# Expert and router products of a mixer pass: split operands or plain float32

**Profiler page.** The page is one execution under the profiler, slowest core; times in us unless marked ns, Lnnn a source line. Parts: engine busy times, 40 slices in busy tenths (PEclk is TensorE's granted clock), DMA queues, the critical chain, the costliest instruction groups (busy, mean ns, idle before and its releaser), DMA issues. The chain is left out here.

```text
span 4575.7 us, 119755 instructions
## 1 busy us (share of the span) xinstructions
PE 3859.9 (84%) x30500; PEld 2972.7 (65%) x30500; DVE 3743.1 (82%) x15338; ACT 3346.0 (73%) x10587; POOL 2554.4 (56%) x3212
## 2 busy tenths in 40 slices
PE   5679999999999999999996878578888888888887
PEld 3356767767667677676774777466666666666666
DVE  8868888888888888888887888568777777777787
ACT  7867777777777777777775767357767767667676
POOL 6645555555555555555550000168878888878887
PEclk7679999999999999999997888789999999999999
DMA  8832222222222222222224554301111111111111
GB/s 266 278 104 61 63 63 61 63 63 62 63 62 63 63 61 63 63 62 63 62 63 199 228 217 161 135 29 44 43 45 40 45 46 40 45 44 43 45 41 29
DMA packets 350239, 376.52 MB, mean 82 GB/s; under 512 B 25137, under 2 KB 291121, under 8 KB 348977
## 3 DMA queue, kind: packets, MB, share of 16 engines
q1 hardware_dynamic: 350000, 374.32, 25.3%
HBM read 205.39 MB, written 168.83 MB: 82 GB/s over the span
## 5 line engine op out<-in xcount | busy, mean ns | idle before, releaser
L536 ACT ACTIVATE prob<-score,least 128x256 f32<-128x256 f32 x2048 | 1017.3, 502 | 20.7 <-DVE least L465 20.7
L465 DVE CUSTOM_DVE_ANT_0 score<-psS,bias 128x256 f32<-128x256 f32 x2048 | 722.6, 418 | 30.2 <-issue 19.4
L594 PE MATMUL psT<-ident,prob 128*128 128x128 f32 x4096 | 630.9, 277 | 35.8 <-ACT prob L536 29.6
L1360 ACT ACTIVATE scaled<-psE,gate 128x128 f32<-128x128 f32 x2048 | 555.5, 395 | 61.4 <-PE psE L75 61.0
L73 PE MATMUL psE<-ewh,xh_m 128*128 128x512 f32 x1024 | 448.9, 438 | 172.7 <-DVE acc L1285 101.8
L437 POOL TENSOR_SCALAR v<-mv 128x2 f32<-128x2 f32 x256 | 49.1, 192 | 970.2 <-DVE mv L515 970.2
L594 PEld LDWEIGHTS psT<-ident,prob 128*128 128x128 f32 x4096 | 468.3, 141 | 93.6 <-ACT prob L536 93.1
L1386 ACT ACTIVATE xc<-t,bsc,rsc 128x128 f32<-128x128 f32 x512 | 204.1, 481 | 427.3 <-POOL bsc L1141 427.3
L457 DVE COPY probT<-psT 128x512 f32<-128x512 f32 x768 | 503.9, 683 | 5.4 <-PE psT L594 4.5
L1166 POOL TENSOR_TENSOR t2e<-t,out_b 128x512 f32<-128x512 f32 x128 | 161.1, 1280 | 516.3 <-DVE out_b L1215 511.2
L1285 DVE SCALAR_TENSOR_TENSOR acc<-psE,gate,acc 128x128 f32<-128x128 f32 x1536 | 444.6, 342 | 0.0
(11 more groups left out here) (189 smaller groups left out, 11187.4 us busy)
## 6 DMA issues: line engine op xcount, KB each, us to landing
wxb<-wx_scratch SPq DMA_DIRECT2D x4, 8200.0 KB, 29.7
x<-in_x SPq DMA_DIRECT2D x64, 512.0 KB, 4.3
zt_scratch<-zt SPq DMA_DIRECT2D x64, 512.0 KB, 4.6
zT<-zt_scratch SPq DMA_DIRECT2D x256, 128.0 KB, 2.3
x_t<-in_x SPq DMA_DIRECT2D x256, 128.0 KB, 2.2
t_scratch<-t SPq DMA_DIRECT2D x256, 128.0 KB, 1.9
wx_scratch<-wx SPq DMA_DIRECT2D x256, 128.0 KB, 1.8
t1b<-t_scratch SPq DMA_DIRECT2D x64, 512.0 KB, 6.3
```

Of the source, the lines that this page charges most:

```text
L465: last = dve.tensor_tensor_reduce(out=score[b][:, t, n, :], in0=psS[n][:, t * COLS:(t + 1) * COLS], in1=bias[:, t, n, :], scale=1.0, scala ...
L536: last = act.activation(prob[b][:, t, n, :], score[b][:, t, n, :], ACT.Exp, bias=least[b][:, t, n:n + 1], scale=-1.0, accum_out=total[b][: ...
L594: last = pe.transpose(psT[n % 2][:, j * COLS + t * P:j * COLS + (t + 1) * P], prob[b][:, t, n, j * P:(j + 1) * P], ident[:])
L1360: last = act.activation(scaled[t // WID][:, t % WID, e, :], psE[i][:, 1, e * P:(e + 1) * P], ACT.Identity, scale=gate[b][:, t, 4 + e:5 + e])
```

**Timings so far.**

| | before |
|---|---|
| median of three executions | 4582.1 us |
| profiled execution, its own time | 4577.5 us |
| its span | 4575.7 us |
| TensorE matmul busy (PE) | 3859.9 us, 84% |
| VectorE busy (DVE) | 3743.1 us, 82% |
| ScalarE busy (ACT) | 3346.0 us, 73% |
| GpSimd busy (POOL) | 2554.4 us, 56% |
| granted TensorE clock, span's mean | 0.954 |

**Reference program.**

```python
def _L1_ffn_ref(x, router_w, router_b, expert_w, expert_b):   # 128 channels, 8 experts, top 2
    router_probs = jax.nn.softmax(x @ router_w + router_b, axis=-1)
    top_p, top_i = jax.lax.top_k(router_probs, K)
    top_p = top_p / jnp.sum(top_p, axis=-1, keepdims=True)
    expert_out = jnp.einsum('bnd,edc->bnec', x, expert_w) + expert_b
    gathered = jnp.take_along_axis(expert_out, top_i[..., None], axis=2)
    return jnp.einsum('bnk,bnkc->bnc', top_p, gathered)
...
t = t + _L1_ffn_ref(_ln_t(t), ...)
```

**Patch.** The low part `xl` and the split weights are gone. ScalarE copies the transposed tokens from PSUM to `xT` in float32, and each expert product is one float32 matmul of 512 columns. The router's product is one float32 matmul of 16 columns with zeros in the second 8.

```diff
-        rwhl = sb("rwhl", [P, 2, EXPERTS], F32R)
+        rw2 = sb("rw2", [P, 2, EXPERTS])
-        ewh, ewl = sb("ewh", [P, EXPERTS * P], F32R), sb("ewl", [P, EXPERTS * P], F32R)
-        xh = [sb(f"xh_m{u}", [P, TILES, P], F32R) for u in range(2)]
-        xl = [sb(f"xl_m{u}", [P, TILES, P], F32R) for u in range(2)]
+        xT = [sb(f"xT_m{u}", [P, TILES, P]) for u in range(2)]
...
-            dve.tensor_copy(rwhl[:, 0, :], rw[:])
-            dve.tensor_copy(ewh[:], ew[:]).then_inc(fold_v, 1)
-            dve.wait_ge(fold_v, 4)
-            dve.tensor_tensor(rwhl[:, 1, :], rw[:], rwhl[:, 0, :].bitcast(F32), ALU.subtract)
-            dve.tensor_tensor(ewl[:], ew[:], ewh[:].bitcast(F32), ALU.subtract)
+            dve.tensor_copy(rw2[:, 0, :], rw[:])
+            dve.memset(rw2[:, 1, :], 0.0).then_inc(fold_v, 1)
...
                 combine(0)
-                if inside(m + 1, NM):
-                    upto(dve, xh_s, m + 2)
-                    dve.tensor_tensor(xl[a][:].rearrange(flat), psC[:].rearrange("p k n -> p (k n)"),
-                                      xh[a][:].bitcast(F32).rearrange(flat), ALU.subtract).then_inc(xl_s, 1)
                 combine(1)
...
-                        last = act.activation(xh[a][:, i * WID:(i + 1) * WID].rearrange(flat), psC[:, i, :],
+                        last = act.activation(xT[a][:, i * WID:(i + 1) * WID].rearrange(flat), psC[:, i, :],
                                               ACT.Identity)
-                    last.then_inc(xh_s, 1)
+                    last.then_inc(xT_s, 1)
...
-                        split3(pe, psE[i][:, half, :], xh[b][:, t, :], xl[b][:, t, :], ewh[:, ws],
-                               ewl[:, ws]).then_inc(ex_mm, 1)
+                        pe.matmul(psE[i][:, half, :], xT[b][:, t, :], ew[:, ws], start=True, stop=True).then_inc(ex_mm, 1)
...
-                    upto(pe, xl_s, m + 2)
+                    upto(pe, xT_s, m + 2)
                     upto(pe, t3_s, m + 3)
...
-                        w_parts = rwhl[:].rearrange("p i e -> p (i e)")
-                        pe.matmul(out, xh[a][:, t, :], w_parts, start=True, stop=False)
-                        last = pe.matmul(out, xl[a][:, t, :], w_parts, start=False, stop=True)
+                        last = pe.matmul(out, xT[a][:, t, :], rw2[:].rearrange("p i e -> p (i e)"), start=True, stop=True)
...
                     upto(pe, ug_s, m + 4)
-                    upto(pe, xl_s, m + 2)
+                    upto(pe, xT_s, m + 2)
```

More of the change, by code:

```diff
@@ L1065, in mixer_pass @@
         mix_mm, mT_s, we_mm, t3_s = sem("mix_mm"), sem("mT_s"), sem("we_mm"), sem("t3_s")
-        state_s, mve_s, nme_s, ve_s, rse_s, mre_s, bse_s, xe_s, xeT_mm, xh_s, xl_s = (
-            sem(n) for n in ("state_s", "mve_s", "nme_s", "ve_s", "rse_s", "mre_s", "bse_s", "xe_s", "xeT_mm", "xh_sm",
-                             "xl_s"))
+        state_s, mve_s, nme_s, ve_s, rse_s, mre_s, bse_s, xe_s, xeT_mm, xT_s = (
+            sem(n) for n in ("state_s", "mve_s", "nme_s", "ve_s", "rse_s", "mre_s", "bse_s", "xe_s", "xeT_mm", "xT_s"))
         route_mm, route_s, th_s = sem("route_mm"), sem("route_s"), sem("th_s")
```

**After the run.** The kernel needs nearly the same time, 0.39% more.

| | before | after |
|---|---|---|
| median of nine executions | 4585.42 us | 4602.59 us |
| lowest to highest | 4575.38 to 4587.12 | 4594.83 to 4609.64 |
| ratio, 95% interval | | 1.0039 [1.0029, 1.005] |
| profiled execution, span | 4575.7 us | 4598.1 us |
| granted TensorE clock, span's mean | 0.954 | 0.958 |

The kernel is 17 us slower. The forecast was slower by 40 us. The two profiled executions lie 22.4 us apart, 5 us more than the medians; what follows takes those two apart.

A forecast was written before the change was run, and what follows sets the result against it. Nothing saturated: TensorE and VectorE lose time in a ring of waits. TensorE's 0.9 us on the path less 0.3 us gives about +0.6 us a block, times 64 about +40 us: 4,622 us, range 4,590 to 4,695.

The forecast's parts named there:

- TensorE's added work: Mixer pass: sixteen plain expert products add 2.9 us a block; 0.9 us of it, after scaled(3) and before the router, counts.
- The 0.88 us per product: TensorE's expert products: 512 columns plain float32 take about 0.88 us, from 16 records of 256 columns in 3.70 us.
- VectorE's relief: Router on TensorE: its wait for the subtraction's low part goes, 0.3 us a block; most of VectorE's saving is off the path.
- the row's 13.7 us: Profile row before the change: the router's total wait for the low part, taken as 0.3 us a block.
- +0.6 us a block times 64: Mixer pass: 0.9 us of TensorE work less 0.3 us, over 64 blocks, about +40 us.
- The forecast's strongest way to a gain: Mixer blocks: VectorE finishes its pair before TensorE asks, the ring turns on VectorE, 0.6 us less a block, 4,544 us; faster 0.12.

The follow-up runs named there:

- run 52: Not a follow-up run but a verb and a count: the engines run 52 of the pass's 64 blocks in a loop; no change or time belongs to it.

**Why the forecast had the direction and more than twice the size.**

Two words for what follows: the engines run 52 of the pass's 64 blocks in a loop of four blocks a round, "the turn" is its jump back, and a straight block is one without it.

**The cause of the slowdown.** A plain float32 product of 512 columns occupies TensorE for 0.86 us, three split products for 0.70. In a block some five of the sixteen lie on the path that closes it: four of tile pair 1 (the second of a block's four pairs of tiles) and one before them. Away from the loop's turn a block went from 24.03 to 24.46 us. Two opposite terms make that up, each shown by a kernel of its own. With the subtraction on VectorE removed and TensorE's work unchanged, a block took 23.66 us: -0.37. From there to the full change, TensorE's longer products add the other 0.79 (24.46 less 23.66). Single parts fit these two: plain products for pair 1 alone gave 24.32 us (23.66 + 0.66, above VectorE's 24.03), and for the other twelve 24.17 us (24.03 + 0.14). With all sixteen plain, putting the subtraction back left the block at 24.48 us.

**TensorE's added work: +2.9 us a block, of which 0.9 us on the path.** Right in mechanism and nearly in size. The four products of tile pair 1 and one of the two just before the transposes were named; what they add measured 0.79 us. The 0.88 us per product, from the 256-column row, was 0.86. Here the Trainium skill, "FP8 and Floating Point Precision", section TensorE Precision Notes, says that true FP32 takes four passes through the array. If each split product is taken as one pass, an estimate by that page is 4/3 x 0.70 = 0.93 us. The trace differs, with 0.86, and the measured value decides.

**VectorE's relief: 0.3 us a block, from the router's wait for the low part.** The size was a little small (0.37 measured), the place was wrong. The sum also spread the row's 13.7 us over 45 blocks, but the row counts 33 waits: 0.4 us in each straight block and none at a turn. In the straight blocks of before the reduction of the router's logits did not wait for TensorE; VectorE reached it last, through its wait for the high part (1.62 us), the subtraction (1.23) and the gating of pair 1. The wait that an engine shows at the removed operation is not the slack of the path; that was seen only by asking which engine the next shared step waited for.

**The step that failed: +0.6 us a block times 64.** The sum took all 64 blocks as alike and priced the straight ones too high. In the kernels that were compared, a straight block pays 0.43 us (0.79 less 0.37), not 0.6, and one block in four holds the turn, where the change was mostly a gain: 26.8 us became about 26.45 in eight of twelve turns, and about 28.5 in the other four. So 36 straight blocks added 17.7 us, 12 turns 2.2 and the other 15 blocks 8.5: 28.4 where 63 times 0.6 makes 38. Of the rest, 7.5 us are time gained before the first of these blocks, 3.9 of them in unchanged passes, and 1.5 us are added at the end; that gives the 22.4 us between the two traced executions. The last 5 us lie between these two and the medians.

Written out without the loop, the two kernels have blocks of 23.88 and 24.48 us, 0.60 apart, and times 38 us apart, close to the forecast +40. That the 0.60 is met so exactly is partly luck: against the 23.66 us that TensorE's own path took, it is 0.82 us for the products less 0.22 for the relief, where the forecast had 0.9 less 0.3. In the loop the straight block of before is 0.15 us longer (24.03 against 23.88) and that of after is not (24.46 against 24.48). Among the looped kernels only the two in which VectorE closes the straight block show this (24.03 inside the loop and 23.85 outside; with the other twelve products plain 24.17 and 24.01); why was not tested. The block just after a turn stays at +0.62.

The waits of before had shown that a turn is another kind of block: 11 times in 45 blocks VectorE stood still, once before it aggregates the statistics and once inside `combine(0)`, its gating of the first pair of tiles, with "issue" as the cause, which means that it waited for nothing that the profile shows, 35.2 us in all:

```profile
DVE mve L1297 <- issue: 18.3, 11, 1.9
DVE acc L1285 <- issue: 16.9, 11, 1.8
```

VectorE's rows at one turn of before and of after show where the gain comes from:

```profile
3710.86 0.64 DVE L1297 BATCH_NORM_AGGREGATE mve<-state 128x2 f32<-128x6 f32 x8 [1.85 <-issue]
3711.46 0.35 DVE L1285 SCALAR_TENSOR_TENSOR acc<-psE,gate,t 128x128 f32<-128x128 f32 x1
3713.15 0.35 DVE L1285 SCALAR_TENSOR_TENSOR acc<-psE,gate,t 128x128 f32<-128x128 f32 x1 [1.34 <-issue]
```

```profile
3710.06 0.64 DVE L1291 BATCH_NORM_AGGREGATE mve<-state 128x2 f32<-128x6 f32 x8 [1.60 <-issue]
3710.67 0.61 DVE L1279 SCALAR_TENSOR_TENSOR acc<-psE,gate,t 128x128 f32<-128x128 f32 x2
3711.19 0.86 DVE L1279 SCALAR_TENSOR_TENSOR acc<-psE,gate,acc 128x128 f32<-128x128 f32 x3
3712.68 0.87 DVE L1279 SCALAR_TENSOR_TENSOR acc<-psE,gate,acc 128x128 f32<-128x128 f32 x3 [0.63 <-DVE acc L1279]
```

VectorE stops twice at this turn: 3.19 us in before, 2.23 in after. The second stop ends 20.2 to 20.8 us after the reduction in all six looped kernels; what differs is how many of the eight operations of `combine(0)` are done by then. In before it is one and in after five, so seven are left in before and three in after, at 0.26 us each. TensorE needs the result of this `combine(0)` before its next four products, so those started 22.0 us after the reduction in before and 21.0 in after. They then took 0.64 us longer (3.54 against 2.90) and the turn came out 0.37 shorter. Nothing in the change aimed at that: it is where the stop happens to fall in VectorE's code. With the subtraction put back into after, two operations were done before the stop and the products started at 21.8.

The stops go with instruction loads, which the trace has as DMA transfers. Of some twelve transfers of 8 KB in a round of the loop, six start at the turn, in all six looped kernels, between 14.8 and 21.5 us after the reduction; the first two precede the first stop's end and the next two the second's. This is their row for the turn of before (queue, kind: packets, MB, share of 16 engines, 3706 to 3716 us):

```profile
q14 instruction: 6, 0.05, 1.7%
```

In after the second of them started 15.6 us after the reduction at eight turns, and VectorE resumed at 17.7 to 17.9; at the other four it started at 15.9 and VectorE resumed at 18.03. That VectorE waits for these loads is read from such times, not from a wait on record.

**The forecast's strongest way to a gain: VectorE's freed 2.4 us shorten a block by 0.6.** With TensorE's work unchanged the freeing gave 0.37 us in a straight block, about half of the 0.79 that TensorE's longer products add, and the kernel took 20 us less. So the gain was real but too small to turn the sign, except at the turns.

**TensorE's clock at the turn.** Some turns are 1.4 to 2 us longer than the others of the same kernel. There TensorE's granted clock fell from 1.00 to 0.50 (from 2.4 to 1.2 GHz) around the four products of pair 1, and records that otherwise start 0.43 us apart started 0.85 us apart. A turn of after from 3914.40 us on, busy us (records) of PE, PEld, DVE, ACT, POOL, then the clock:

```profile
3914.40:3917.70 3.30, 3.30 (x5) 1.35 (x4) 1.31 (x5) 0.00 (x0) 2.56 (x3) 0.50 0.00 0
```

Of twelve turns in each trace the clock fell in one of before, four of after, nine without the subtraction, nine with the other twelve products plain, eleven with pair 1 plain, and all twelve with the subtraction put back into after; written out, in none. So the total time of each variant holds a share that is the clock's and not the change's, some 2 us a turn in after.

**What stays open.** Which turns meet the low clock. Ahead of the products TensorE has little to do while it waits for VectorE: the first product started 2.3 to 2.4 us after the last transpose at the four turns of after where the clock fell and 1.9 to 2.2 us at the other eight. But in before it was 3.0 to 3.3 us at all twelve turns, and the clock fell at one. The executions of after spread over 15 us; different numbers of such turns would do that, but only one execution of each kernel was traced.

**What to carry to other kernels.**

A loop's turn can cost more than a change inside the body: here about 2.8 us in every fourth block, and the kernel before was 50 us faster written out. So take a block's time apart by its place in the loop before multiplying a gain or loss by the number of blocks, and test a small change in the written-out form too. When an operation is removed, look for what the next shared step waits for; the removed operation's own waits do not give the saving. When an engine seems to pause, read its granted clock in that window before calling it a stop. Compare how often a wait occurs with the number of blocks: 33 waits in 45 blocks meant two kinds of block. And where split operands are made from one, three short products beat one float32 product here (0.70 against 0.86 us), though the engine that made the low part then closed the block.

**What the runs showed of the hardware.**

- A float32 product of 512 columns started 0.86 us before the next, one of 256 columns 0.43 us (two records of 0.216); three split products of 512 columns took 0.70 (at a granted clock of 1.00). At a granted clock of 0.50 the records of the float32 product of 512 columns started 0.85 us apart instead of 0.43. The router's records of 16 columns started 0.11 us apart in plain and in split form: at that width the operand type made no difference.
- At a turn of the loop the granted clock of TensorE fell from 1.00 to 0.50 in 1 to 12 of 12 turns, by the kernel, after a wait of TensorE for VectorE; in the straight blocks between these turns, and in the written-out kernels from 3100 to 4500 us, it stayed at 1.00. Each fall made the four products that met it 1.2 to 2.4 us longer.
- At the turn of the loop VectorE stopped twice, 1.6 to 1.9 us and 0.4 to 2.0 us, and six transfers of 8 KB of the kind "instruction" started around the stops. With the 52 blocks written out the kernel before took 49.6 us less (4532.64 against 4582.24) for the same work. The Trainium skill, "Advanced Engine Details and Errata", section ISA Cache, describes a small instruction cache per engine with few, long lines, larger on TensorE; a jump back that has to load instructions again would look like these stops. The page has lines of 16 KB; the transfers at the turns here had 8 KB. In the loop from 3200 to 4300 us the traces of before and after have instruction transfers on one queue alone (134 and 131 of 8 KB), in the written-out kernels on a second one too (38 and 31 of 16 KB), and there VectorE did not stop in this way.
